# The 64-channel corner table made by one float32 product per piece in place of five bfloat16 products

## What was changed

The 64-channel table takes features and weights as float32. Each piece is one product with 64 rows in place of five; each block has one float32 transpose in place of four bfloat16 ones, and one copy on VectorE in place of five steps. The weights come straight from the input, 64 x 125 x 64, at the start of the stage. The loads, the split and the stores of the wide weights in the earlier stages go. The 32-channel tables stay as they are.

```diff
 class HalfWeights:
     def load(self, eng, sem):
-        for n in range(2):
-            to = self.raw_wide[n * D_HID:(n + 1) * D_HID, 0:self.WIDE]
-            eng.dma_start(to.rearrange("p (k o) -> p k o", k=K3), stn2_w.rearrange("k i o -> i k o")).then_inc(sem, 16)
     def split(self, dve, c, i):
-        as_is(dve, first, w)
         c.after(as_is(dve, u, v))
-        dve.tensor_tensor(w, w, first, ALU.subtract)
         c.after(dve.tensor_tensor(v, v, u, ALU.subtract))
-        as_is(dve, third, w)
         ...
-        as_is(dve, first[D_HID:], third[D_HID:])
-        dve.tensor_tensor(w, w, third, ALU.subtract)
         ...
-        as_is(dve, third, w)
     def store(self, eng, sem):
-        for n in range(2):
-            eng.dma_start(self.wide[n], self.halves[n][:, 0:self.WIDE]).then_inc(sem, 16)
 class Table:
-        self.stacks = (0, LO, 2 * LO, K) if K == D_HID else (0, LO, 2 * LO)
-        self.weights = [sb(k, ph, "weights", [LO, rows * side * C], BF16) for _ in weights]
-        if K == D_HID:
-            first, third = self.weights
-            self.terms = ((0, first, LO), (1, first, LO), (2, first, LO), (3, third, LO), (2, third, K))
-        else:
-            self.terms = tuple((n, self.weights[0], LO) for n in range(3))
+        self.halved = K != D_HID
+        self.steps = 4 if self.halved else 0
+        part = BF16 if self.halved else F32
+        self.copies, self.stacks, self.depth = (LO // K, 3, LO) if self.halved else (1, 1, K)
+        self.ident = k.ident16 if self.halved else k.ident
+        self.weights = [sb(k, ph, "weights", [self.depth, rows * side * C], part) for _ in weights]
     def three(self, dve, c, of, b):
+        if not self.halved:
+            dve.sem_inc(self.ready, 1)
+            dve.tensor_copy(to[:, 0, 0], of).then_inc(self.taken, 1)
+            return
     def flip(self, pe, g, b):
-        for n, start in enumerate(self.stacks):
-            m = nc.tensor.transpose(self.turned_p[:, n, :], flat[:, start:start + LO], self.k.ident16[:])
+        for n in range(self.stacks):
+            m = nc.tensor.transpose(self.turned_of[:, n, :], flat[:, n * self.depth:(n + 1) * self.depth], self.ident[:])
     def multiply(self, pe, g, b, i, parts):
-            for n, (stack, weight, rows) in enumerate(self.terms):
-                m = nc.tensor.matmul(self.made_p[s % banks][:, 0:w], self.turned[b][0:rows, stack, :],
-                                     weight[0:rows, at:at + w], start=n == 0, stop=n == len(self.terms) - 1)
+            for n in range(self.stacks):
+                m = nc.tensor.matmul(self.made_p[s % banks][:, 0:w], self.turned[b][:, n, :],
+                                     self.weights[0][:, at:at + w], start=n == 0, stop=n == self.stacks - 1)
 def program(...):
-            gin_layers(k, s_rows, d_rows, wide.making(k.v, k.halves.wide))
+            gin_layers(k, s_rows, d_rows, wide.making(k.v, [stn2_w.rearrange("k i o -> i k o")]))
```

More of the change, by code:

```diff
@@ L301, with __init__ @@
 class HalfWeights:
[L306 to L310, removed]
+    SLIM, TENT = K3 * D_IN, 16 * D_IN
+    def __init__(self, k, conv_w, tent_w):
+        self.of = conv_w, tent_w
         self.slim = dram(k, "slim_w", [LO, self.SLIM + self.TENT], BF16)
     def hold(self, k):
[L315 to L319, removed]
+        self.step = -(-(self.SLIM + self.TENT) // SPLIT_STEPS)
+        self.raw = sb(k, None, "raw_slim", [LO, self.step * SPLIT_STEPS])
+    LOADS = 2 * 3
     def load(self, eng, sem):
-        stn2_w, conv_w, tent_w = self.of
-        for n in range(2):
-            to = self.raw_wide[n * D_HID:(n + 1) * D_HID, 0:self.WIDE]
-            eng.dma_start(to.rearrange("p (k o) -> p k o", k=K3), stn2_w.rearrange("k i o -> i k o")).then_inc(sem, 16)
+        conv_w, tent_w = self.of
         for n in range(3):
-            rows = self.raw_slim[n * D_IN:(n + 1) * D_IN, :]
+            rows = self.raw[n * D_IN:(n + 1) * D_IN, :]
             eng.dma_start(rows[:, 0:self.SLIM].rearrange("p (k o) -> p k o", k=K3),
@@ L333, in clear @@
     def clear(self, dve):
-        dve.memset(self.raw_wide[:, self.WIDE:], 0.0)
-        dve.memset(self.raw_slim[0:3 * D_IN, self.SLIM + self.TENT:], 0.0)
-        return dve.memset(self.raw_slim[3 * D_IN:, :], 0.0)
+        dve.memset(self.raw[0:3 * D_IN, self.SLIM + self.TENT:], 0.0)
+        return dve.memset(self.raw[3 * D_IN:, :], 0.0)
     def parts(self, k, ph):
-        self.halves = [sb(k, ph, "halves", [LO, self.step_wide * SPLIT_STEPS], BF16) for _ in range(2)]
-        self.thirds = sb(k, ph, "thirds", [LO, self.step_slim * SPLIT_STEPS], BF16)
+        self.thirds = sb(k, ph, "thirds", [LO, self.step * SPLIT_STEPS], BF16)
     STEPS = 4
     def split(self, dve, c, i):
-        wide, slim = bass.ds(i * self.step_wide, self.step_wide), bass.ds(i * self.step_slim, self.step_slim)
-        w, first, third = self.raw_wide[:, wide], self.halves[0][:, wide], self.halves[1][:, wide]
-        v, u = self.raw_slim[:, slim], self.thirds[:, slim]
+        slim = bass.ds(i * self.step, self.step)
+        v, u = self.raw[:, slim], self.thirds[:, slim]
         second, last_ = slice(D_IN, 2 * D_IN), slice(2 * D_IN, 3 * D_IN)
-        as_is(dve, first, w)
         c.after(as_is(dve, u, v))
-        dve.tensor_tensor(w, w, first, ALU.subtract)
         c.after(dve.tensor_tensor(v, v, u, ALU.subtract))
-        as_is(dve, third, w)
         as_is(dve, u[second], v[second])
         c.after(as_is(dve, u[last_], v[last_]))
-        as_is(dve, first[D_HID:], third[D_HID:])
-        dve.tensor_tensor(w, w, third, ALU.subtract)
         c.after(dve.tensor_tensor(v[last_], v[last_], u[last_], ALU.subtract))
-        as_is(dve, third, w)
         return as_is(dve, u[last_], v[last_])
     def store(self, eng, sem):
-        for n in range(2):
-            eng.dma_start(self.wide[n], self.halves[n][:, 0:self.WIDE]).then_inc(sem, 16)
         eng.dma_start(self.slim, self.thirds[:, 0:self.SLIM + self.TENT]).then_inc(sem, 16)
-    STORES = 16 * 3
+    STORES = 16
 class Sorter:
@@ L1159 @@
 class Table:
-    STEPS = 4
     def __init__(self, k, ph, src, K, weights, C, rows, side, wide, piece, table, tail=None, shared=False, banks=5, zs=2):
@@ L1182, in __init__ @@
         self.takers = [s % 2 if shared else 0 for s in range(2 * self.parts)]
-        self.copies = LO // K
-        self.stacks = (0, LO, 2 * LO, K) if K == D_HID else (0, LO, 2 * LO)
         self.weights_of = weights
-        self.weights = [sb(k, ph, "weights", [LO, rows * side * C], BF16) for _ in weights]
-        if K == D_HID:
-            first, third = self.weights
-            self.terms = ((0, first, LO), (1, first, LO), (2, first, LO), (3, third, LO), (2, third, K))
-        else:
-            self.terms = tuple((n, self.weights[0], LO) for n in range(3))
-        self.now = [sb(k, ph, "now", [LO, 3, self.copies, K], BF16) for _ in range(2)]
-        self.rest = [sb(k, ph, "rest", [LO, K]) for _ in range(2)]
-        self.turned = [sb(k, ph, "turned", [LO, len(self.stacks), LO], BF16) for _ in range(2)]
+        self.halved = K != D_HID
[4 more added lines that the diff above has]
+        self.weights = [sb(k, ph, "weights", [self.depth, rows * side * C], part) for _ in weights]
+        self.now = [sb(k, ph, "now", [LO, self.stacks, self.copies, K], part) for _ in range(2)]
+        self.rest = [sb(k, ph, "rest", [LO, K]) for _ in range(2)] if self.halved else None
+        self.turned = [sb(k, ph, "turned", [self.depth, self.stacks, LO], part) for _ in range(2)]
         self.z = [sb(k, ph, "z", [LO, min(rows, piece * most) * self.cells * self.unit]) for _ in range(zs)]
-        self.turned_p = pb(k, ph, "turned_p", [LO, 8, LO], BF16)
+        self.turned_p = pb(k, ph, "turned_p", [self.depth, 1024 if self.halved else 512], part)
+        self.turned_of = self.turned_p[:, 0:self.stacks * LO].rearrange("p (n l) -> p n l", n=self.stacks)
         self.made_p = [pb(k, ph, f"made_p{n}", [LO, 512]) for n in range(self.banks)]
@@ L1210, in load @@
         for to, of in zip(self.weights, self.weights_of):
-            sp.dma_start(to[:], of).then_inc(self.weighed, 16)
+            to = to[:] if self.halved else to[:].rearrange("p (k o) -> p k o", o=self.C)
+            sp.dma_start(to, of).then_inc(self.weighed, 16)
         sp.wait_ge(self.weighed, 16 * len(self.weights))
@@ L1242, in three @@
     def three(self, dve, c, of, b):
-        to, rest = self.now[b], self.rest[b][:]
+        to = self.now[b]
+        if not self.halved:
+            dve.sem_inc(self.ready, 1)
+            dve.tensor_copy(to[:, 0, 0], of).then_inc(self.taken, 1)
+            return
+        rest = self.rest[b][:]
         part = lambda n: to[:, n]
@@ L1256, in begin_copies @@
         act.wait_ge(self.flipped, 1)
-        self.k.nc.scalar.copy(self.turned[0][:], self.turned_p[:, 0:len(self.stacks), :]).then_inc(self.copied, 1)
+        self.k.nc.scalar.copy(self.turned[0][:], self.turned_of).then_inc(self.copied, 1)
```

(13 more changed lines are left out.)

## What the kernel has to compute

```python
def spline_conv(x, row, col, basis, idx, W, b):
    z = jnp.einsum('ni,kio->nko', x, W).reshape(N * K, Fout)   # K = 125; 64 -> 64 here, 32 -> 32 in the last one
    gathered = z[col[:, None] * K + idx]
    msg = jnp.einsum('es,eso->eo', basis, gathered)
    out = jax.ops.segment_sum(msg, row, num_segments=N)
    ...
h = jax.nn.elu(spline_conv(ones, row, col, basis, idx, stn1_w, stn1_b))   # does not depend on x
h = jax.nn.elu(spline_conv(h, row, col, basis, idx, stn2_w, stn2_b))      # 64 channels: this table
```

## Where the time went without the edit

| what | value |
|---|---|
| median of 3 runs | 11143.53 us |
| the profiled execution's own time | 11145.8 us |
| its span | 11144.0 us |
| PE, PEld busy | 5771.2 us (52%), 4335.0 us (39%) |
| DVE, ACT busy | 7047.2 us (63%), 2350.2 us (21%) |
| POOL busy | 7527.5 us (68%) |
| mean granted TensorE clock | 0.614 |

### One profiled run, no edit

One profiled execution on the slowest core, in us unless ns is written; L12 is line 12 of the kernel. 1 busy time (PEld: TensorE's weight loads), 2 busy tenths in 40 slices (PEclk: granted clock), 3 DMA queues, 4 the chain that ended last, 5 costly groups with the idle time before them and its releaser, 6 DMA issues. The chain is left out here.

```text
span 11144.0 us, 166196 instructions
## 1 busy us (share of the span) xinstructions
PE 5771.2 (52%) x38753; PEld 4335.0 (39%) x38894; DVE 7047.2 (63%) x17175; ACT 2350.2 (21%) x5158; POOL 7527.5 (68%) x10729
## 2 busy tenths in 40 slices
PE   4323244444689997676665742222354444752322
PEld 3322244433444443555555722222224444332322
DVE  6555576665544443788887767777646666655555
ACT  0000022222145553222227910000031111310000
POOL 3888888886078884787770046666438888148887
PEclk8555555555599996666665555555565555875555
DMA  6332222221666663333332369999622222887777
GB/s 195 111 112 74 60 60 63 64 62 41 187 222 238 239 238 99 78 83 80 82 76 86 107 255 360 368 362 354 265 90 46 46 47 46 275 290 220 223 219 197
DMA packets 894011, 1760.59 MB, mean 158 GB/s; under 512 B 486088, under 2 KB 486397, under 8 KB 889006
## 3 DMA queue, kind: packets, MB, share of 16 engines
q0 software_dynamic: 317952, 1023.05, 30.1%
q1 hardware_dynamic: 536750, 598.12, 16.3%
q10 hardware_dynamic: 39168, 138.04, 3.1%
HBM read 1150.21 MB, written 611.50 MB: 158 GB/s over the span
## 5 line engine op out<-in xcount | busy, mean ns | idle before, releaser
L1417 POOL DMA_INDIRECT got<-corners,now x1664 | 1840.0, 1106 | 1707.5 <-DVE now L1674 946.3
L1417 POOL DMA_INDIRECT got<-node_rows,now x1664 | 1661.5, 998 | 823.9 <-issue 760.1
L1749 PE MATMUL acc_p<-msg,hot_s 128*128 128x64 f32 (+1 forms) x3328 | 758.0, 413 | 2013.8 <-DVE msg L1731 2013.8
L1749 PEld LDWEIGHTS acc_p<-msg,hot_s 128*128 128x128 f32 x3328 | 725.5, 330 | 2047.8 <-issue 2047.8
L1313 PE MATMUL made_p<-weights,turned 128*128 128x320 bf16 (+3 forms) x7571 | 1409.4, 315 | 41.9 <-ACT z L1279 25.3
L147 POOL MEMSET spare<- 128x192 f32 x4944 | 1376.9, 279 | 2.4
L1417 POOL DMA_INDIRECT got<-patches,now x832 | 888.1, 1067 | 401.7 <-DVE now L1405 264.3
L889 POOL DMA_INDIRECT d_rows<-row x832 | 941.6, 1132 | 185.9 <-issue 152.1
L659 POOL DMA_INDIRECT s_rows<-row_now,pos_i x784 | 847.2, 1081 | 155.4 <-issue 124.1
L1313 PEld LDWEIGHTS made_p<-weights,turned 128*128 128x128 bf16 (+1 forms) x7595 | 634.5, 97 | 775.0 <-issue 343.9
L1279 ACT COPY z<-made_p 128x384 f32<-128x384 f32 (+3 forms) x1495 | 751.7, 507 | 703.5 <-PE made_p L1313 614.5
(11 more groups left out here) (399 smaller groups left out, 12179.4 us busy)
## 6 DMA issues: line engine op xcount, KB each, us to landing
corners<-z SPq DMA_DIRECT2D x245, 960.0 KB
corners<-z SPq DMA_DIRECT2D x98, 864.0 KB
d_rows<-empty ACTq DMA_DIRECT2D x32, 1586.0 KB
row<-d_rows SPq DMA_DIRECT2D x104, 488.0 KB
corners<-z SPq DMA_DIRECT2D x49, 672.0 KB
s_rows<-empty ACTq DMA_DIRECT2D x32, 962.0 KB
row<-s_rows SPq DMA_DIRECT2D x104, 296.0 KB
got<-node_rows,now POOLq DMA_INDIRECT x1664
```

Source lines behind the costliest of these rows:

```text
L1417: pool.indirect_dma_start(out=to[b][:, t, :], out_offset=None, in_=table, in_offset=bass.IndirectOffsetOnAxis(ap=indices.now[b][:, t:t + 1 ...
L1749: m = nc.tensor.matmul(at_block(acc, block_of(k, pe, t)), hot_s[b2][:, t, :], msg[b2][:, t, :], start=False, stop=False)
```

## Timing with the edit

The kernel now needs 2.5% more time.

The kernel became slower: 11430.55 us (median of 8 runs, 11423.07 to 11441.74) against 11154.01 us before (8 runs, 11134.65 to 11160.02); the ratio is 1.0251, 95% interval 1.024 to 1.0262. The forecast was 11092 us, faster. The profiled execution took 11428.2 us, its span is 11425.8 us.

A forecast was written before the change was run, and what follows sets the result against it. The prediction took TensorE to bound the table stage, with GpSimd's gathers next: cheaper products would bring the stage from 1256 to near 1200 us, a gain of 50 to 55 us, giving 11092 us, in 8 of 10 cases 11070 to 11130.

The forecast's parts named there:

- the price of a float32 product: Table stage, TensorE: 512 columns take 0.98 us at clock 0.50, 320 about 0.55; a piece 0.65 to 0.72 us.
- the price of a weight load: Table stage, TensorE: a wide weight load adds little; 16 products of 64 columns take 3.67 us, 0.23 each.
- GpSimd's 16 gathers: Table stage, per block: gather 0.971 us, memset 0.275 and about 0.17 of issue make 1.42 us, so 16 take 22.7.
- even at the low clock: Table stage, TensorE: a piece was estimated at 0.65 to 0.72 us even at the low clock, 16 to 18 us per block.
- the forecast's own sum: Table stage, TensorE per block: 16 to 18 us of pieces, 20 to 21.5 us with sums and transposes.
- GpSimd is the next limit: Table stage: about 1180 us of gathers plus some 15 us of start and last sums, near 1200 instead of 1256.
- the weight split and its store: They lie beside GpSimd's scatters; nothing was counted for them.
- The way to lose that the forecast named: Table stage: 64-row float32 products take twice the figure, 1.3 us a piece, block about 36 us, time near 11740 us.
- every slower outcome: Whole kernel: slower by over 0.2%, chance 0.07.

## Afterwards

### Why the prediction was wrong

**The main cause.** The change replaced products that mostly use 128 rows by products of 64 rows, and with them TensorE's clock in this stage fell from 1.00 to 0.50, although TensorE was busy all the time (1479.00 of 1479.00 us). A piece of the table (320 columns; a block of 128 nodes has 25) then costs 1.07 us instead of 0.89, the sums between the pieces get slower too, a block takes 30.3 us instead of 24.0, and the stage 1562.9 us instead of 1256.2. Two runs show that it is the rows. The changed kernel with its float32 products filled to 128 rows (features halved in value and put twice, weights loaded twice) ran at 0.89 in this stage and took 11071.25 us; the kernel before with its bfloat16 products cut to 64 rows ran at 0.50 there and took 11780.83 us.

The Trainium skill, "TensorE: Matmul & The Clock Gate", section "What's actually happening", says that the array is throttled by default and that sustained activity releases it. By that rule alone this stage should have run at 2.4 GHz; the trace of the changed kernel does not agree (clock 0.50, 1.2 GHz, with TensorE busy in the whole stretch), and the measurement decides: by the records TensorE can be busy without a break and stay at the low level.

**The step that failed: the price of a float32 product.** The forecast read a timeline row of a dense layer, 1.96 us for "x2" instructions of 512 columns, as two products of 0.98 us each, and so put a piece of 320 columns at 0.65 to 0.72 us at the low clock. The two instructions were one product. (Its scaling slipped too: 0.98 us for 512 columns is 0.61 for 320, not the 0.55 it wrote, but its range had room for that.) In the kernel before, the dense layer on that row makes 13 products and its line has 26 instructions, which was there to be counted; after the change 1225 products are 2450 instructions. The row of 16 float32 instructions in 3.67 us, from which the forecast took the price of a weight load, was 8 products in the same way. At 0.53 us an instruction, 1.07 us a piece, the term was mis-sized by a factor of about 1.6. With 1.07 us a block's pieces take 26.7 us at the low clock, and the sums and the transpose bring it to the 30.3 measured. That is above the 22.7 us of GpSimd's 16 gathers, below which the forecast had put TensorE.

The Trainium skill, "FP8 and Floating Point Precision", section "TensorE Precision Notes", says that true float32 takes four passes through the array. The traces agree: 0.53 us at 1.2 GHz is 640 cycles, twice 320 columns, for each of the two instructions.

**Beside it: the clock was taken as a bound and not as an effect.** The forecast priced the product "even at the low clock" and took that as safe. It did not ask at which level the new products would run. At the high one, the new products would have been cheap enough in spite of the misreading: 0.27 us an instruction, 0.54 us a piece, in the run with 128 rows. And at the low one a piece of 0.72 us, had the price been right, would have left a block at 21.5 us by the forecast's own sum, still under 22.7. By these figures, which no run tests together, it took both the doubled price and the low clock to make the kernel slower.

**Right: GpSimd is the next limit, at about 1200 us.** With one bfloat16 product per piece in place of five the stage took 1201.4 us and the kernel 11098.66 us, 0.42% below before; with 128-row float32 products the stage took 1210.6 us and its sums waited 305 us for gathers. In this stage, then, a cheaper TensorE won 46 and 55 us of 1256.2 in the two runs that had one.

**Not contradicted: the weight split and its store lay beside other work.** The forecast counted nothing for them. Without them the table's stage starts 2.2 us earlier, but the start scatters by more than that: from 3089.7 to 3096.9 us in the three kernels with the split, from 3082.6 to 3090.7 in the three without.

**The way to lose that the forecast named** (float32 products at twice its price, 1.3 us a piece and 11740 us) is the one that came, with 1.07 us and 11430. It named the right term, though with no reason why the price should double, and the 0.07 that the forecast gave to every slower outcome was far too low.

**Open.** The stages behind the table take 22.7 us less after the change (6772.2 against 6794.9 us), a gain for which the forecast had no term. In the attention scores the stretch from the first to the last use of a group is 37.3 us shorter (1294.2 us against 1331.5), and the other stages together take some 15 us more. All kernels without the wide split show the gain, whatever clock their table was made at: the three take 6772.2 to 6775.7 us behind the table, the three with it 6794.9 to 6810.6. What in the change does this was not tested.

### What to carry to other kernels

Count instructions against products before taking a price from a row: one float32 product is two instructions here. When a change alters how many rows of the array a product uses, read the granted clock of the closest stretch as part of the price, and look at whether the new form has ever run at the high level; here five bfloat16 products of 320 columns took 0.89 us at clock 1.00 with four of them at 128 rows, and 1.33 us at 0.50 with all at 64. And ask what the next limit leaves to win before paying for a change: here it was about 50 us of a 1256 us stage.

### What the runs showed of the hardware that was not expected

- Rows and clock: 64-row products kept the clock at 0.50, in float32 (1479 us) and in bfloat16 (1793 us), with TensorE busy without a break. In the same stage the clock was 1.00 with bfloat16 products mostly of 128 rows (TensorE busy 1174.83 of 1176 us) and 0.89 with float32 ones of 128 rows (860.39 of 1143). With one 128-row bfloat16 product per piece, TensorE idle for more than half of the stretch (busy 521.74 of 1133), it was 0.63.
- One kernel sat at both levels with the same work: 783 us at 0.50, then 990 us at 1.00, its pieces at 2.01 and 1.11 us.
- Switching costs time. Between 128-row bfloat16 products the two 64-row float32 instructions of a piece take 1.36 us at clock 0.50, alone 1.07. That this is the change of type is not shown, as the rows change with it: five bfloat16 products of 320 columns take 1.56 us at clock 0.50 when one of them has 64 rows and four have 128, and 1.33 when all have 64.
